# Routed experts of a mixture-of-experts block: gate and up products with the weights stationary instead of the activations

## The diff under test

Gate and up are computed with the weights as the stationary operand and the transposed rows as the moving one (128 columns), so the products come out transposed and the activations need no transpose of their own. The 176 columns of each matrix are cut into 112 and 64; the two pieces of 64 share one matmul of 128 output rows, so a block has three products of two k steps each. VectorE first copies the expert's 704 weights per partition to a buffer at a fixed address (hold); the transposed rows are now copied by ScalarE. The multiply by up is two instructions that write the stationary operand of down directly. Down has chunks of 112 and 65 rows (64 and one row held at zero). Gate and up of block n+1, instead of n+2, are issued before down_rows of block n.

```diff
+            def copy_x(c, n):                                   # ScalarE
+                act_e.wait_ge(x_turned, n + 1)
+                if not isinstance(n, int) or n >= 2:
+                    act_e.wait_ge(gu_done, n - 1)
+                nc.scalar.activation(xT[:, c % 2], banks[0][:, 0:C].rearrange("p (k n) -> p k n", k=KC),
+                                     ACT.Copy).then_inc(xT_copied, 1)
...
-                nc.scalar.activation(act_g[:, c % 2, :], banks[1 + c % 2][:, 0:M], ACT.Silu).then_inc(silu_done, 1)
-
-            def copy_act(c, n):
-                act_e.wait_ge(act_turned, n + 1)
-                wait(act_e, y_done, n - 1)
-                nc.scalar.activation(aT[0:KD, c % 2, :, :], banks[3][0:KD, 0:2 * P].rearrange("p (m n) -> p m n", m=2),
-                                     ACT.Copy).then_inc(aT_copied, 1)
+                nc.scalar.activation(act_g[0:KD, c % 2, :, :], banks[1 + c % 2][0:KD, 0:2 * P].rearrange("p (m n) -> p m n", m=2),
+                                     ACT.Silu).then_inc(silu_done, 1)
...
                     n = R * turn + c                             # ScalarE's loop
+                    if not first(n):
+                        weigh((c - 1) % R, n - 1)
+                    if not last or c + 2 < R:
+                        copy_x(c, n + 2)
                     if not last or c + 1 < R:
                         silu(c + 1, n + 1)
-                    copy_act(c, n)
-                    if not first(n):
-                        weigh((c - 1) % R, n - 1)
...
+            def hold(c, n, e):                                  # VectorE
+                if not isinstance(n, int) or n >= 2:
+                    dve.wait_ge(gu_done, n - 1)
+                both = gate_up[:, bass.ds(e * (KC * M2), KC * M2)].rearrange("p (k a m) -> p k a m", k=KC, a=2)
+                V.tensor_copy(held_main[:, c % 2], both[:, :, :, 0:KD])
+                V.tensor_copy(held_tail[:, c % 2], both[:, :, :, KD:M]).then_inc(held_ready, 1)
...
-                V.tensor_tensor(act[:, c % 2, :], act_g[:, c % 2, :], banks[1 + c % 2][:, M:M2], ALU.mult).then_inc(act_done, 1)
+                ps = banks[1 + c % 2]
+                V.tensor_tensor(aT[0:KD, c % 2, 0, :], act_g[0:KD, c % 2, 0, :], ps[0:KD, 2 * P:3 * P], ALU.mult)
+                V.tensor_tensor(aT[0:KR, c % 2, 1, :], act_g[0:KR, c % 2, 1, :], ps[KR:2 * KR, P:2 * P],
+                                ALU.mult).then_inc(act_done, 1)
...
+                experts = load_values(dve, mybir.EngineType.DVE, 0, turn, 2, R)
                 for c in range(R):                              # VectorE's loop
                     n = R * turn + c
                     if not last or c + 2 < R:
-                        copy_x(c, n + 2)
-                    if not last or c + 1 < R:
-                        multiply(c + 1, n + 1)
+                        hold(c, n + 2, experts[c])
                     if not first(n):
                         bound_tokens((c - 1) % R, n - 1)
                     pick_weight(c, turn, n)
                     if last and c == R - 1:
                         bound_tokens(c, n)
+                    if not last or c + 1 < R:
+                        multiply(c + 1, n + 1)
...
-            def gate_and_up(c, n, e):                           # TensorE
+            def gate_and_up(c, n):
                 pe.wait_ge(xT_copied, n + 1)
-                for k in range(KC):
-                    last = mm(banks[1 + c % 2][:, 0:M2], xT[:, c % 2, k, :],
-                              gate_up[:, bass.ds(e * (KC * M2) + k * M2, M2)], start=k == 0, stop=k == KC - 1)
+                pe.wait_ge(held_ready, n + 1)
+                ps = banks[1 + c % 2]
+                for j, n_out in enumerate((KD, 2 * KR, KD)):
+                    for k in range(KC):
+                        tails = held_tail[:, c % 2, k].rearrange("p a m -> p (a m)")
+                        w = tails if j == 1 else held_main[:, c % 2, k, j // 2, :]
+                        last = mm(ps[0:n_out, j * P:(j + 1) * P], w, xT[:, c % 2, k, :],
+                                  start=k == 0, stop=k == KC - 1)
...
-                for m in range(2):
-                    last = mm(banks[4 + c % 2][:, 0:C], aT[0:KD, c % 2, m, :],
-                              down[0:KD, bass.ds(e * C + m * E * C, C)], start=m == 0, stop=m == 1)
+                for m, rows_of in enumerate((KD, KR + 1)):
+                    last = mm(banks[4 + c % 2][:, 0:C], aT[0:rows_of, c % 2, m, :],
+                              down[0:rows_of, bass.ds(e * C + m * E * C, C)], start=m == 0, stop=m == 1)
...
                         turn_x((c + 2) % R, n + 2, turn + (c + 2) // R)
-                    turn_act(c, n)
-                    if not first(n):
-                        down_rows((c - 1) % R, n - 1, experts[c])
-                    if not last or c + 2 < R:
-                        gate_and_up(c, n + 2, experts[c + 3])
-                    if last and c == R - 1:
-                        down_rows(c, n, experts[c + 1])
+                    if not last or c + 1 < R:
+                        gate_and_up(c + 1, n + 1)
+                    down_rows(c, n, experts[c])
```

More of the change, by code:

```diff
@@ L33, in build_block @@
     M2 = 2 * M
-    KD = M // 2
+    KD = 112
+    KR = M - KD
     SM = sh_gate_w.shape[1]
@@ L172, in build_block @@
         yw = part(R * C).rearrange("p (s c) -> p s c", s=R)
-        act_g = part(2 * M).rearrange("p (s m) -> p s m", s=2)
-        act = part(2 * M).rearrange("p (s m) -> p s m", s=2)
+        act_g = part(2 * 2 * P).rearrange("p (s m n) -> p s m n", s=2, m=2)
         rec = part(R * REC).rearrange("p (s w) -> p s w", s=R)
         pair_weight = part(R)
-        map_i = down[96:97, 0:3 * MAP_W + 1].bitcast(i32)
-        assert KD <= 96
+        map_i = down[96:97, E * C:E * C + 3 * MAP_W + 1].bitcast(i32)
+        assert KR == 64
+        held = XH[:, 6:11, :].rearrange("p i w -> p (i w)")[:, 0:2 * KC * M2].rearrange("p (s f) -> p s f", s=2)
+        held_main = held[:, :, 0:KC * 2 * KD].rearrange("p s (k a m) -> p s k a m", k=KC, a=2)
+        held_tail = held[:, :, KC * 2 * KD:].rearrange("p s (k a m) -> p s k a m", k=KC, a=2)
         gb_again = gate_up[:, 2 * NT * C:2 * NT * C + B * C].rearrange("p (b c) -> p b c", b=B)
@@ L215, in build_block @@
         scattered = [sem(f"scattered{s}") for s in range(R)]
-        x_turned, xT_copied, gu_done, silu_done, act_done, act_turned, aT_copied, y_done, y_scaled = (
-            sem(n) for n in ("x_turned", "xT_copied", "gate_up_done", "silu_done", "act_done", "act_turned", "aT_copied", "y_done", "y_scaled"))
+        x_turned, xT_copied, gu_done, silu_done, act_done, y_done, y_scaled, held_ready = (
+            sem(n) for n in ("x_turned", "xT_copied", "gate_up_done", "silu_done", "act_done", "y_done", "y_scaled", "held_weights_ready"))
+        tail_clear = sem("tail_row_clear")
         OT = 4
@@ L371, in load_last_turn, with load_values @@
             return 1 + eng.value_load(map_i[0:1, 3 * MAP_W:3 * MAP_W + 1], min_val=FEWEST - 1, max_val=TURNS - 2)
-        def load_values(eng, which, section, turn, first):
+        def load_values(eng, which, section, turn, first, count):
             _, values = nc.values_load_multi_w_load_instructions(
-                map_i[0:1, bass.ds(section * MAP_W + 1 + first + R * turn, 2 * R)], engines=(which,),
+                map_i[0:1, bass.ds(section * MAP_W + 1 + first + R * turn, count)], engines=(which,),
                 min_val=0, max_val=(E - 1, (T - P) * PITCH + E - 1)[section],
@@ L442, in _ @@
             sp.wait_ge(gb_stored, 16)
-            for m in range(2):
-                sp.dma_start(dn_v[0:KD, m, :].rearrange("p (e c) -> p e c", e=E),
-                             down_w[:, m * KD:(m + 1) * KD, :].rearrange("e p c -> p e c")).then_inc(ld_late, 16)
+            for m, (a, n) in enumerate(((0, KD), (KD, KR))):
+                sp.dma_start(dn_v[0:n, m, :].rearrange("p (e c) -> p e c", e=E),
+                             down_w[:, a:a + n, :].rearrange("e p c -> p e c")).then_inc(ld_late, 16)
+            sp.dma_start(dn_v[KR:KR + 1, 1, :].rearrange("p (e c) -> p e c", e=E),
+                         down_w[:, 0:1, :].rearrange("e p c -> p e c")).then_inc(ld_late, 16)
             SP = mybir.EngineType.SP
@@ L468, in load_records @@
                 sp.dma_start(rec[:, c, :], pair_rows[bass.DynSlice(col, P, PITCH), C:C + REC]).then_inc(rec_loaded[c], 16)
-            cols = load_values(sp, SP, 1, 0, 0)
+            cols = load_values(sp, SP, 1, 0, 0, 2 * R)
             await_dispatched(R - 1)
@@ L475, in step @@
             def step(turn, last):
-                cols = load_values(sp, SP, 1, turn, 0)
+                cols = load_values(sp, SP, 1, turn, 0, 2 * R)
                 if not last:
@@ L801, in _ @@
             await_read(act_e, ("map",))
+            for c in range(2):
+                copy_x(c, c)
             silu(0, 0)
@@ L1142, in _ @@
             await_read(dve, ("map",))
```

(52 more changed lines are left out.)

## The computation

```python
g = jnp.einsum('th,ehm->etm', xf, gate_w)
u = jnp.einsum('th,ehm->etm', xf, up_w)
eo = jnp.einsum('etm,emh->eth', jax.nn.silu(g) * u, down_w)
routed = jnp.einsum('te,eth->th', combine, eo)
shared = jax.nn.silu(xf @ sh_gate_w) * (xf @ sh_up_w) @ sh_down_w
return (routed + shared).reshape(b, s, h)
```

## The kernel as it stood

| | us |
|---|---|
| median of 3 runs (lowest, highest) | 519.2 (518.69, 521.28) |
| the profiled execution, its span | 521.38, 519.6 |
| TensorE busy, whole span | 474.0 (91%) |
| TensorE busy from 260 to 300 us | 40.00 of 40.00, granted clock 1.00 |
| VectorE, ScalarE, GpSimd busy in that stretch | 16.61, 17.29, 23.83 of 40.00 |
| first and last of the 104 scatters issued at | 232.3, 494.7 |
| median time from a scatter's issue to its landing | 4.3 |
| fetch of the sums, their addition and the output, from the last scatter on | about 25 |

### Its profile

The page is one execution under the profiler, slowest core; times in us unless marked ns, Lnnn a source line. Parts: engine busy times, 40 slices in busy tenths (PEclk is TensorE's granted clock), DMA queues, the critical chain, the costliest instruction groups (busy, mean ns, idle before and its releaser), DMA issues.

```text
span 519.6 us, 9681 instructions
## 1 busy us (share of the span) xinstructions
PE 474.0 (91%) x2026; PEld 323.9 (62%) x2027; DVE 242.2 (47%) x985; ACT 171.8 (33%) x429; POOL 284.8 (55%) x254
## 2 busy tenths in 40 slices
PE   3799889888799999999999999999999999998657
PEld 3354655547546466567777777777677777776422
DVE  1924687935987282134444444334434344443204
ACT  2232232221223222234444444444444344444300
POOL 1500811377677777755665566565656565666610
PEclk9699897898978999999999999999999999999859
DMA  7999611133348889957666666766675646556486
GB/s 277 336 329 362 229 42 41 40 126 126 129 143 237 290 293 330 352 171 109 108 96 113 113 108 108 125 100 103 101 121 104 101 87 119 95 92 89 56 264 242
DMA packets 86194, 83.27 MB, mean 160 GB/s; under 512 B 22329, under 2 KB 80155, under 8 KB 86172
## 3 DMA queue, kind: packets, MB, share of 16 engines
q1 hardware_dynamic: 64284, 52.58, 35.2%
q0 software_dynamic: 19584, 28.33, 28.1%
q10 hardware_dynamic: 2304, 2.10, 1.2%
HBM read 43.13 MB, written 40.90 MB: 162 GB/s over the span
## 4 chain that ended last, share of the span: by engine, by line
PE 79%; DMA 9%; DVE 5%; issue 4%; ACT 2%; POOL 1%; SPq 0%; POOLq 0%; DVEq 0%; ACTq 0%
PE bank L1488 20%; PE bank L1507 15%; PE bank L1402 8%; DMA token_sums<-tok_buf,dest 6%; PE bank L1302 6%; PE bank L1413 4%; PE bank L1481 4%; PE bank L1498 4%; PE bank L1542 3%; PE bank L1288 3%; PE bank L1204 2%; PE bank L1375 2%; DMA XH<-in_L_attn_x 1%; PE bank L1236 1%; PE bank L1258 1%
## 5 line engine op out<-in xcount | busy, mean ns | idle before, releaser
L612 POOL DMA_INDIRECT token_sums<-tok_buf,dest x104 | 161.9, 1557 | 105.8 <-ACT tok_buf L798 72.5
L1488 PE MATMUL bank<-gate_up,tok_buf 128*128 x416 | 140.8, 460 | 1.3 <-DVE tok_buf L1150 1.2
L582 POOL DMA_INDIRECT pair_rows<-XH,rows_i x96 | 95.1, 990 | 43.9 <-issue 28.7
L1507 PE MATMUL bank<-down,tok_buf 88*128 x416 | 108.8, 384 | 0.0
L1488 PEld LDWEIGHTS bank<-gate_up,tok_buf 128*128 128x128 f32 x416 | 78.0, 189 | 31.5 <-issue 4.1
L1150 DVE COPY tok_buf<-bank 128x256 f32<-128x256 f32 x104 | 44.2, 425 | 85.4 <-PE bank L1481 82.7
L798 ACT ACTIVATE tok_buf<-bank,tok_buf 128x256 f32<-128x256 f32 x104 | 49.2, 473 | 94.6 <-POOLq L611 77.1
L1507 PEld LDWEIGHTS bank<-down,tok_buf 88*128 88x128 f32 x416 | 70.6, 190 | 7.5 <-issue 0.2
L1167 DVE SCALAR_TENSOR_TENSOR dest<-own_expert,tok_buf 128x1 int32<-128x1 int32 (+1 forms) x104 | 16.5, 159 | 74.8 <-POOLq L611 74.5
L1481 PEld LDWEIGHTS bank<-ident,tok_buf 128*128 128x128 f32 x208 | 27.3, 141 | 34.1 <-issue 25.6
L783 ACT ACTIVATE tok_buf<-bank 128x176 f32<-128x176 f32 x104 | 32.8, 315 | 42.6 <-PE bank L1488 42.3
(11 more groups left out here) (166 smaller groups left out, 469.6 us busy)
## 6 DMA issues: line engine op xcount, KB each, us to landing
tok_buf<-pair_rows SPq DMA_DIRECT2D x104, 128.0 KB, 2.8
gate_up<-in_L_ffn_gate_w SPq DMA_DIRECT2D x8, 704.0 KB, 8.4
gate_up<-in_L_ffn_up_w SPq DMA_DIRECT2D x8, 704.0 KB, 9.0
down<-in_L_ffn_down_w SPq DMA_DIRECT2D x2, 2816.0 KB
pair_rows<-sh_rows SPq DMA_DIRECT2D x1, 5120.0 KB, 18.9
gate_up<-token_sums SPq DMA_DIRECT2D x8, 512.0 KB, 6.0
XH<-in_L_attn_x SPq DMA_DIRECT2D x4, 512.0 KB, 10.3
out<-gate_up SPq DMA_DIRECT2D x4, 512.0 KB, 2.7
```

What stands on the lines that cost most here:

```text
L582: nc.gpsimd.indirect_dma_start(out=pair_rows, out_offset=bass.IndirectOffsetOnAxis(ap=rows_i[:, t, k:k + 1], axis=0), in_=XH[:, t, :], in_ ...
L612: nc.gpsimd.indirect_dma_start(out=token_sums[c % 2], out_offset=bass.IndirectOffsetOnAxis(ap=dest[:, c:c + 1], axis=0), in_=yw[:, c, :], ...
L1488: last = mm(banks[1 + c % 2][:, 0:M2], xT[:, c % 2, k, :], gate_up[:, bass.ds(e * (KC * M2) + k * M2, M2)], start=k == 0, stop=k == KC - 1)
L1507: last = mm(banks[4 + c % 2][:, 0:C], aT[0:KD, c % 2, m, :], down[0:KD, bass.ds(e * C + m * E * C, C)], start=m == 0, stop=m == 1)
```

## On the chip

Slower: a run takes 0.74% more time than it did.

| | before | changed |
|---|---|---|
| median of 9 runs each (lowest, highest), us | 520.75 (516.78, 522.84) | 523.42 (520.58, 526.51) |
| ratio to before, 95% interval | | 1.0074 (1.0048 to 1.0100) |
| span of the profiled execution, us | 519.6 | 521.1 |
| TensorE busy, whole span, us | 474.0 | 466.7 |
| step from scatter to scatter, us | 2.548 | 2.586 |

The kernel is slower by 0.7%. A second set, in a later experiment, gave 1.0067 (1.0035 to 1.0098). The step is the distance from the first scatter's issue to the last, divided by 103: (496.5 - 230.1)/103 = 2.586. Such steps, 103 of them, make 3.9 us; the spans of the two profiled executions differ by only 1.5 us, as the first scatter came 2.2 us earlier in the changed one (230.1 instead of 232.3).

What follows compares the result with a forecast made beforehand. TensorE and the scatter chain were taken as almost balanced, the scatters setting the loop's end. Of TensorE's 9 us gain 0 to 3 us would come through, against a few us given back: 519.5 us, no change, range 511 to 535.

Steps and rivals of the forecast that it cites:

- TensorE's gain: Expert loop: two activation transposes (0.22 us) go, twelve passes cost 1.3 to 1.4 us against 1.19; block 2.40 us, 0.09 less.
- where the gain would go: Expert loop: TensorE and scatter chain almost balanced, scatters set the end; 77.1 of weigh's 94.6 us idle ends with GpSimd.
- 0 to 3 us of it: Expert loop: of TensorE's 9 us over 104 blocks, only 0 to 3 us expected, since scatters still come every 2.5 us.
- the give-back: VectorE's multiply and the silu, behind waits for GpSimd with one block of lead instead of two, return a few us.
- the shorter lead: Multiply and silu get one block of lead instead of two, behind waits for GpSimd; claimed to cost a few us.
- the copies against the descriptors: VectorE's new copies hold up GpSimd's descriptor work, 1557 ns a scatter; one way to 0.15 us a block more.
- The strongest other way: Copies delay GpSimd's descriptors, or late scatters stall TensorE: 0.15 us a block more, 535 us; chance of slower 0.40.
- the copies themselves: VectorE takes on 704 elements in two copies, 0.9 to 1.1 us, staying under the period with little slack.

## Review

### Why the prediction was half right

**Main cause.** The changed kernel's loop is paced by the landing of the accumulating scatters. Two sum tensors alternate, so the scatter of block n must wait until that of block n-2 has landed. By the semaphore times of all 104 scatters in the trace before, issue to landing takes 4.1 us on average (the view's median of 4.3 covers only those whose landing it could place). 66 of the other 102 start 0.8 to 1.15 us, median 0.9, after the landing that they wait for, and 27 more right behind the issue ahead of them. So two blocks need about 5.0 us, 2.5 us a block, whatever TensorE does; TensorE's own 2.49 was hardly less, and 2.41 brings nothing. With two sum tensors the change was worth nothing, and weigh, ScalarE's scaling of a block's result, idled 122.6 us behind GpSimd instead of 77.1. With four, each scatter waiting for the one three blocks back, the changed kernel took 507.67 us instead of 523.42, and the kernel before 516.0: there the same change was worth 8.3 us. (These two runs add only two of their four sums.) So there was no gain; that the kernel is even 0.7% slower comes at least in part, in all likelihood, from VectorE's new copies, which lengthen the scatters' mean issue from 1557 to 1594 ns (below).

**Right: TensorE's gain.** The prediction put twelve passes of 128 columns at 1.3 to 1.4 us and the block at 2.40 us instead of 2.49. The trace has 1.32 and 2.41. The price of a pass came from the router's sixteen weight loads at 0.12 us apiece and from transposes 0.11 us apart, and the lower one held; 2.40 is the sum with it, the upper would have given 2.48.

**Right: where the gain would go.** The prediction read from weigh's releaser that the two chains are almost balanced and that the scatters set the end, though the chain of waits of before named TensorE for 79%. The four sum tensors confirm it: weigh then waits for TensorE in 104 of 104 blocks, and in 98 of 104 with the change. In the kernel before they gave 5 us, most of it outside TensorE's step, which fell only from 2.543 to 2.528 us; with the change they took it from 2.61 to 2.48.

**Wrong: "0 to 3 us of it", and so no change.** None of it came through, and the kernel lost 0.7%: 2.7 us by the medians of nine runs, 0.038 us a step (2.548 to 2.586) in the profiled executions. The step that was mis-sized is the give-back: a few us of it were set against 0 to 3 us of gain and were to leave nothing; the runs have no gain and a loss beside it.

**Not shown: the shorter lead.** The prediction's reason for the give-back was that multiply and silu, with one block of lead instead of two and behind waits for GpSimd, would cost a few us. (In the kernel before, gate and up of block n+2 are issued ahead of down of block n, in the changed one those of block n+1.) With four sum tensors the same order and lead ran at 2.42 us a block, so they limit nothing by themselves. But there weigh met 2 waits for GpSimd instead of 86, so that run does not test the lead behind such waits. The run that keeps order, lead and waits and takes the hold-up of the issues away, with the weights multiplied by ones instead of copied, took 1.0031 (1.0000 to 1.0063) of the time before: order and lead cost about 3 us at most.

**Right mechanism, wrong size: the copies against the descriptors.** The strongest other way was that VectorE's copies hold up GpSimd's work on a scatter, or the lead lets late scatters stall TensorE, at 0.15 us a block and 535 us. The copies do hold it up: the mean issue is 1594 ns instead of 1557, 0.04 us more, a quarter of that. 21 of the 73 issues that met a copy took over 1.60 us; when the copies were made by a slower instruction, the issue stayed at 1559 ns, and of the 86 that met it only the first of all was over 1.60 us, as before. That this costs time is shown by the two ends: copies made twice, 1709 ns and 1.0123 (1.0085 to 1.0161); by the slower instruction, with VectorE as full, 1.0031 (1.0000 to 1.0063). The Trainium skill, page "SBUF — State Buffer", section "SBUF: two separate sides", says that a float32 copy within SBUF runs in a mode that takes the port which GpSimd needs for writing descriptors; the runs agree that such copies delay the issue, with 1594 and 1709 against 1559 ns.

**Mis-sized: the copies themselves.** The prediction took 0.9 to 1.1 us for 704 elements, by the rate of a copy out of PSUM (425 ns for 256), which strictly gives 1.17. They took 404 + 290 = 694 ns. That left VectorE more slack than was thought, at 22 of 40 us.

**Open.** How much of the 0.7% is the held-up issues' was not settled: the changed kernel's interval overlaps both that of the slower instruction and that of the doubled copies. The steps of 2.586, 2.555 and 2.61 us point the same way, but each is from one execution, and executions of one kernel differ by 5 us and more, 0.05 us a step. The copies alone in the kernel before gave 1.0023 (0.9995 to 1.0050), which settles nothing by itself.

### What to carry to other kernels

A busy share of 100% and a chain of waits that names one engine do not show that this engine sets the end: look for a second chain of the same length, here a wait that is released by a landing DMA. Before an engine's step is shortened, compare the step from issue to issue of whatever drains its results; if that is as long, lengthen its distance first (more target buffers), and only then is the engine's gain paid out. What the further buffers cost, here two more sums to clear and to add, was not measured and has to be set against it. Moving work to an idle engine is not free when its fast copies share something with the engine that issues the slow chain.

### What the runs showed of the hardware

The hold-up is narrow. In the changed kernel's timeline a scatter's issue from 411.52 us meets two copies at its end:

```profile
411.52 1.74 POOL L618 DMA_INDIRECT token_sums<-tok_buf,dest  x1 [0.38 <-issue]
...
412.78 0.38 DVE L1168 COPY XH<-gate_up 128x448 f32 x1
413.08 0.28 DVE L1169 COPY XH<-gate_up 128x256 f32 x1
```

An issue that is not held up ends after 1.55 us, here at 413.07, while the first copy runs until 413.16; this one ended at 413.26, 0.1 us after that copy. Another issue met copies in its middle:

```profile
399.63 1.55 POOL L618 DMA_INDIRECT token_sums<-tok_buf,dest  x1 [1.78 <-ACT tok_buf L806]
...
400.35 0.54 DVE L1168 COPY XH<-gate_up 128x448 f32 x1
```

It kept its 1.55 us, and the copy took 0.54 instead of 0.38. So either side can wait, and GpSimd seems to need what the copies hold only in parts of an issue. The timelines fit this. In the changed kernel 19 of the 21 held-up issues met the copies from 0.9 us after their start on, and the other two within their first 0.7 us. With four sum tensors the order of work falls otherwise: there 39 issues met copies only between 0.25 and 1.27 us after their start, and none of them took over 1.60 us. No run placed the copies on purpose.

Twelve float32 passes with a weight load of 112 or 128 columns each came 0.11 us apart (1.32/12). Before, four passes of 352 moving columns took 1.19 us, 0.30 each, and in proportion that is 0.11 us for 128 columns. So three times as many weight loads added next to nothing here. In the router, with 32 moving columns each, loads came no closer than that, 0.12 us apart (1.86/16).
